# Writing the window mask into the scores by eight products in 64 x 32 tiles

**Trace summary.** The page is one execution under the profiler, slowest core; times in us unless marked ns, Lnnn a source line. Parts: engine busy times, 40 slices in busy tenths (PEclk is TensorE's granted clock), DMA queues, the critical chain, the costliest instruction groups (busy, mean ns, idle before and its releaser), DMA issues. The chain is left out here.

```text
span 3935.9 us, 173961 instructions
## 1 busy us (share of the span) xinstructions
PE 3711.3 (94%) x65792; PEld 2529.8 (64%) x65792; DVE 3223.8 (82%) x6438; ACT 2892.6 (73%) x5873; POOL 3062.5 (78%) x3927
## 2 busy tenths in 40 slices
PE   4898998699999999999999999999999999999997
PEld 2344443377777777777777777777777777777775
DVE  7777776488888888888888888888888888888885
ACT  4466666477777777777777777777777777777774
POOL 4211111699999999999999999999999999999993
PEclk8798989899999999999999999999999999999998
DMA  2422220322222322223222223222232222222222
GB/s 77 74 37 38 30 34 1 90 67 64 64 64 64 92 64 64 64 64 92 64 64 64 64 73 83 64 64 64 64 92 64 64 64 64 75 64 64 64 65 55
DMA packets 176134, 250.64 MB, mean 64 GB/s; under 512 B 46726, under 2 KB 65796, under 8 KB 175108
## 3 DMA queue, kind: packets, MB, share of 16 engines
q1 hardware_dynamic: 176004, 248.94, 25.8%
HBM read 39.08 MB, written 8.39 MB: 12 GB/s over the span
## 5 line engine op out<-in xcount | busy, mean ns | idle before, releaser
L1059 PE MATMUL w_ring<-w_wqkv,w_xs 128*128 (+1 forms) x2304 | 1154.9, 604 | 22.9 <-DMA w_scales<-in_L_ffn_k_scale 19.3
L1450 POOL TENSOR_TENSOR w_qr<-w_raw,w_tc 128x512 f32<-128x512 f32 x384 | 489.3, 1274 | 164.7 <-PE w_ring L1079 159.1
L1464 POOL TENSOR_TENSOR w_qr<-w_qr,w_qrot 128x512 f32<-128x512 f32 x384 | 572.3, 1490 | 0.0
L1059 PEld LDWEIGHTS w_ring<-w_wqkv,w_xs 128*128 128x128 f32 x2304 | 378.5, 191 | 188.7 <-issue 162.1
L1457 POOL TENSOR_TENSOR w_qrot<-w_raw,w_tc 128x512 f32<-128x512 f32 x384 | 485.9, 1276 | 0.0
L653 DVE TENSOR_REDUCE a_row_max<-a_ring 128x1 f32<-128x512 f32 (+3 forms) x608 | 366.6, 655 | 123.6 <-PE a_ring L480 65.8
L622 POOL TENSOR_SCALAR_AFFINE_SELECT a_probs<-a_probs 128x512 f32<-128x512 f32 x128 | 81.9, 640 | 461.2 <-ACT a_probs L587 461.2
L1135 PEld LDWEIGHTS w_ring<-w_pts,w_vw 64*64 64x64 f32 x24576 | 378.3, 135 | 95.0 <-issue 95.0
L587 ACT ACTIVATE a_probs<-a_wide 128x512 f32<-128x512 f32 (+1 forms) x608 | 310.4, 581 | 159.7 <-PE a_wide L501 157.4
L1250 ACT ACTIVATE w_ksq<-w_ring 128x512 f32<-128x512 f32 x384 | 229.3, 597 | 266.6 <-PE w_ring L1059 266.6
L1135 PE MATMUL w_ring<-w_pts,w_vw 64*64 64x32 f32 x24576 | 400.0, 220 | 5.8 <-issue 4.2
(11 more groups left out here) (158 smaller groups left out, 8662.3 us busy)
## 6 DMA issues: line engine op xcount, KB each, us to landing
w_vw<-w_v SPq DMA_DIRECT2D x1152, 128.0 KB, 2.3
w_vw<-w_v SPq DMA_DIRECT2D x768, 64.0 KB, 2.0
a_q_stack<-q_parts SPq DMA_DIRECT2D x144, 64.0 KB
a_k_stack<-k_parts SPq DMA_DIRECT2D x144, 64.0 KB
w_wqkv<-in_L_ffn_Wqkv SPq DMA_DIRECT2D x6, 1536.0 KB, 6.1
q_parts<-ap_parts SPq DMA_DIRECT2D x8, 384.0 KB, 3.4
k_parts<-ap_parts SPq DMA_DIRECT2D x8, 384.0 KB, 3.5
w_wo<-in_L_ffn_Wo SPq DMA_DIRECT2D x12, 256.0 KB, 3.4
```

The costliest lines, as they stand in the source:

```text
L1059: nc.tensor.matmul(bank(what, i, u)[:], xs[u][:], rhs, start=True, stop=True).then_inc(done, 1)
L1450: nc.gpsimd.tensor_tensor(by_head(qr[i][:]), by_head(raw[i][:]), wide(table(u, Q_COS)), ALU.mult).then_inc(q_straight[i], 1)
L1464: nc.gpsimd.tensor_tensor(qr[i][:], qr[i][:], qrot[i][:], ALU.add).then_inc(q_added[i], 1)
```

**Old kernel.**

| what | value |
|---|---|
| time, median of 3 runs | 3942.09 us (3939.62 to 3942.71) |
| span of the profiled execution | 3935.9 us |
| PE busy | 3711.3 us (94%) |
| PE weight loads (PEld) busy | 2529.8 us (64%) |
| DVE busy | 3223.8 us (82%) |
| ACT busy | 2892.6 us (73%) |
| POOL busy | 3062.5 us (78%) |

**Task.**

```python
DIM, DEPTH, HEADS, DIM_HEAD, WINDOW, QK_SCALE = 128, 6, 16, 64, 32, 8.0   # x: (4, 1024, 128)
def local_attention(q, k, v):
    ...
    bq = q.reshape(b, h, nw, w, d)
    ...
    bk2, bv2 = (look(bk), look(bv))         # the window before, and this one: 64 keys
    ...
    mask = (it < jb) | (it > jb + w) | (jb == -1)
    sim = jnp.einsum('bhwie,bhwje->bhwij', bq, bk2) * QK_SCALE
    sim = jnp.where(mask, -jnp.finfo(sim.dtype).max, sim)
    attn = jax.nn.softmax(sim, -1)
    out = jnp.einsum('bhwij,bhwje->bhwie', attn, bv2)
for i in range(DEPTH):
    x = attn_layer(shift_tokens(x), Wqkv[i], q_scale[i], k_scale[i], Wo[i]) + x
    x = ffn_layer(shift_tokens(x), ln_g[i], ln_b[i], W1[i], b1[i], W2[i], b2[i]) + x
```

**Modification.** The mask table in SBUF becomes one [128 x 512] tile: in each half of 64 rows, rows 0 to 31 hold the mask of a window, rows 32 to 63 the one that hides the window before the first. A selector of 64 rows x 32 columns (an identity of 32, with the lower 32 rows zero in `sel`, an identity in `sel_first` for the first block of a sequence) picks them. Each of the eight 64 x 32 tiles of the scores (`w`, `e`) gets one product of 512 columns. A step on ACT, `choose_rows`, writes `sel_first` for each pair. On PE the register values for the waits are made ahead of them, and one wait is added.

```diff
@@ setup of the constants, ACT
-                nc.scalar.copy(ident_bf[:], t.ident[:])
+                nc.scalar.copy(mask_bf[:].rearrange("p (j k) -> p j k", j=8), masks[:, MASK].unsqueeze(1).broadcast_to([P, 8, WIN]))
+                nc.scalar.copy(sel_both[:], masks[:, SEL])
+                nc.scalar.activation(sel[:], masks[:, SEL], ACT.Copy, scale=masks[:, ROWS + 1:ROWS + 2])
                 for n in range(PAIRS_B):
-                    nc.scalar.copy(mask_bf[:, n, :].rearrange("p (j k) -> p j k", j=8),
-                                   masks[:, min(n, 1), :].unsqueeze(1).broadcast_to([P, 8, WIN]))
+                    at = ROWS + min(n, 1)
+                    nc.scalar.copy(first[:, n:n + 1], masks[:, at:at + 1])
@@ scores, PE
+                hold(pe, r + 1, *[bank_before("sc", e, u, r)[1] for e in range(2)])
+                fixed_wait(pe)
                 for e in range(2):
                     bank_free(pe, "sc", e, u, r)
-                slot = r % PAIRS_B if u == 0 else 1
-                for e in range(2):
-                    nc.tensor.matmul(bank("sc", e, u)[:], ident_bf[:], mask_bf[:, bass.ds(slot, 1), :].rearrange("p s n -> p (s n)"),
-                                     start=True, stop=False, skip_group_check=True)
+                if u == 0:
+                    wait(pe, sel_ready, r + 1)
+                for w in range(4):
+                    for e in range(2):
+                        d = slice(HD * e, HD * (e + 1))
+                        chosen = sel_first if u == 0 and w == 0 else sel
+                        nc.tensor.matmul(bank("sc", e, u)[BAND * w:BAND * (w + 1), :], chosen[d, :], mask_bf[d, :],
+                                         start=True, stop=False, skip_group_check=True)
                 hold(pe, 2 * r + (u + 1))
                 fixed_wait(pe)
@@ ACT
+            def choose_rows(r):
+
+                if outside(r):
+                    return
+                chunk(act, scored, r, 0, back=2)
+                nc.scalar.activation(sel_first[:], sel_both[:], ACT.Copy, scale=first[:, bass.ds(r % PAIRS_B, 1)]).then_inc(sel_ready, 1)
+
@@ body of ACT's loop
                 exps(pair - 2, 1, 1)
+                choose_rows(pair - 1)
                 build_xs(pair, 0)
```

More of the change, by code:

```diff
@@ L744, in windowed @@
         rope_tab = sb("rope_tab", [P, S // P, 4 * HD])
-        mask_bf = sb("mask_bf", [P, PAIRS_B, 512], BF16)
-        ident_bf = sb("ident_bf", [P, P], BF16)
+        mask_bf = sb("mask_bf", [P, 512], BF16)
+        sel = sb("sel", [P, BAND], BF16)
+        sel_both = sb("sel_both", [P, BAND], BF16)
+        sel_first = sb("sel_first", [P, BAND], BF16)
+        first = sb("first", [P, PAIRS_B])
         tiny = sb("tiny", [P, 2 * HEADS])
@@ L811, in windowed @@
                                                              two("q_stored"))
+        sel_ready = sem("sel_ready")
         scored, maxed, shifted, exped, summed = sem("scored"), two("maxed"), two("shifted"), two("exped"), two("summed")
@@ L826, in windowed @@
         with ExitStack() as pre, nc.Block() as block:
-            masks = pre.enter_context(nc.sbuf_tensor("w_masks", [P, 2, WIN], F32))
+            masks = pre.enter_context(nc.sbuf_tensor("w_masks", [P, WIN + BAND + 2], F32))
+            MASK, SEL, ROWS = slice(0, WIN), slice(WIN, WIN + BAND), WIN + BAND
             @block.sync
@@ L1822, in shape_constants @@
     seen = (j >= i % BAND) & (j <= i % BAND + BAND)
-    seen_first = seen & ((i >= BAND) | (j >= BAND))
-    masks = np.stack([np.where(m, f(0.0), f(MASKED)) for m in (seen_first, seen)], 1).astype(f)
+    row = i % WIN
+    mask = np.where(row < BAND, np.where(seen, f(0.0), f(MASKED)), np.where(j < BAND, f(MASKED), f(0.0)))
+    rows = np.concatenate([np.ones((P, 1)), np.where(row < BAND, 1.0, 0.0)], 1)
+    masks = np.concatenate([mask, np.where(i % BAND == np.arange(BAND)[None, :], 1.0, 0.0), rows], 1).astype(f)
     later = np.where(np.arange(P)[None, :] > np.arange(P)[:, None], f(MASKED), f(0.0)).astype(f)
```

**Forecast.** PE was taken to bound the layers (493.63 of 500 us busy). Saving 0.2 us in each of 192 blocks gives 38 us; less a tenth for waits on DVE, about -35 us: 3907 us, range 3884 to 3943.

**After the run.** New time over old: 0.9956, so close to no change.

| | before | changed |
|---|---|---|
| time, median | 3940.99 us (3939.62 to 3942.71, 4 runs) | 3922.02 us (3919.23 to 3929.32, 4 runs) |
| ratio | | 0.9956, 95% interval 0.9944 to 0.9969 |
| span of the profiled execution | 3935.9 us | 3927.6 us |

The account below looks back on a forecast made before the run.

Parts of the forecast that it names:

- the side that was called likely: The whole kernel: faster by over 0.2%, given 0.75, against 0.13 for within 0.2% and 0.12 for slower.
- PE bounds the layers: In the layers PE is busy 493.63 of 500 us, so what leaves its queue there shortens the span.
- All eight products overlap: Mask products of a block, in eight different tiles: the mask streams in 0.22 us plus a short ramp.
- products on the same rows: Rival at the mask: four products reading the same 64 rows stream in turn, 0.88 us, +84 us, 4026 us; slower had 0.12.
- the count of five at once: Rival at the mask: five tiles together, as in the scores, 0.35 us, gain only 17 us; no chance of its own.
- A score product follows as its tile comes free: Between mask and scores: each score product can start once its tile is free, after the mask's 0.22 us of streaming.
- the term of 0.2 us saved a block: Mask and scores on PE: overlapping mask products save 0.2 us in each of 192 blocks, 38 us.
- Wait and register value count as nothing: On PE: the mask slot's register choice goes, a wait and a register value come; counted as nothing.
- The extra ACT step is off the path: On ACT: the small added operation for each pair lies off the path; no size given.
- The drain moves ahead of the mask: Change from full array to tiles moves ahead of the mask, where at the loop's head PE already idles 0.14 us.
- the term of 0.1 us: Just before the scores: the change from the full array to tiles takes about 0.1 us.
- A tenth given to waits on DVE: In the layers: a tenth of the gain is lost to waits on DVE, leaving about -35 us.

**Why the prediction was right, and its gain too large.**

Forecast was 3907 us, 35 us less, on the ground that eight mask products in eight tiles overlap; measured were 3922 us, 19 us less (ratio 0.9956, 0.9944 to 0.9969), inside the range and on the side that was called likely. The main cause of the smaller gain is PE's queue: three semaphore instructions for waits long met, 0.106 us each, stand between the mask and the scores, and the short mask no longer covers them. With two waits in place of five there the kernel took 3888.8 us, 33 us less.

**PE bounds the layers: right.** Before the change PE was busy 493.63 of 500 us in a stretch of the layers, and what left its queue shortened the span: the stretches of PE's timeline around the mask and the scores of a pair's two blocks shrank by 0.224 us together, the pair itself by 0.225 us (32.819 to 32.594), and about 90 pairs run at that pace.

**All eight products overlap: right.** They take 0.41 us together, one 0.386, and a second set of eight put behind them started 0.22 us after the first. Neither rival came true: products on the same rows did not stream one after another (which was to give 4026 us), and the count of five at once, taken from the scores, did not limit these.

**A score product follows as its tile comes free, 0.22 us after the mask: this step failed,** and with it the term of 0.2 us saved a block was mis-sized: 0.112 us a block came (0.225 a pair). The interval from mask to scores fell from 0.533 to 0.495 us in the first block of a pair and from 0.535 to 0.383 in the second. The array was ready after 0.215 us, as runs with fewer waits there showed. PE's queue was not: the scores wait for five semaphores that have all been met, and three semaphore instructions 0.106 us apart carry them; in the first block of a pair a register operation of 0.11 us stands ahead of them too. Two full products of 0.43 us had covered them; a mask of 0.22 us no longer does. With two waits in place of five the interval was 0.238 and 0.215 us and the kernel took 3888.8 us, 52 us less than before, so that the array alone would have given more than the 35 us of the forecast; the same two waits in the kernel before changed nothing (3939.8 us); and a second set of mask products cost 0.065 us a pair behind the five waits and 0.389 behind the two. That the scores wait for the mask products to retire was tried by that second set too, and is wrong.

**Wait and register value count as nothing: wrong in its parts, nearly right in sum.** The register that chose the mask slot had cost 0.16 us a pair at the head of the loop (with a fixed slot the kernel before took 3921.0 us). The new wait on the selector gave about as much back: 0.105 us a pair for its instruction and 0.09 us more between mask and scores, 16 us in all (3905.7 us without it), against the 19 us of the register. The extra ACT step is off the path, as was said: without it nothing more was gained (3905.3 us).

**The drain moves ahead of the mask:** in the second block the stretch ahead of the mask grew by 0.045 us, and in the first it fell by 0.060, to which the register operation and the wait above contributed. The Trainium skill, "TensorEngine Tiling (Array Packing)", Key Properties, says that a change of tiling mode drains the array; no run here parts that from the other terms ahead of the mask. Behind it the term of 0.1 us is borne out: before, the scores started 0.309 us after the second full product (0.215 us of streaming and 0.094 more), and 0.215 us after the tile products where few waits stood between.

**A tenth given to waits on DVE: not there.** The pair kept all of the 0.224 us. Such a loss appeared only at 32.15 us a pair, where taking another 0.105 us a pair from PE moved the time from 3888.8 only to 3886.7 us and POOL was busy 476 of 500 us.

**What to carry to other kernels.**

When an operation is made shorter, ask what its time had been covering: here three semaphore instructions of 0.106 us each, all for waits long met, took the larger part of the gain (33 of 52 us) and showed in the profile only as "issue" idle time of the weight loads. Waits on semaphores of one in-order engine can be folded into the last of them; it is worth nothing while long products hide them (3939.8 against 3940.7 us) and 33 us once they do not. Here nothing ran beside a wait or a register operation at the head of the loop body, and each cost its full 0.1 to 0.17 us an iteration.

**What the runs showed of the hardware.**

- Eight bf16 products of 512 columns in eight 64 x 32 tiles start 0.003 us apart and leave the array after 0.215 us (a second set, or the scores, started then), the time of one, though four of them read the same 64 rows.
The queue runs ahead beside transposes (five waits moved there cost 0.00 us) but did not at the head of the loop body (the same waits cost 0.43 us, with the register value for them; the first queue instruction started 0.455 us after the last pass ahead of it). That the loop's branch holds it there is likely and not shown.
- The Trainium skill, "Perfetto Trace Analysis", Identifying Dependency Chains, says that semaphore instructions may be inserted ahead of one that waits on several engines; the trace shows them, three for five waits, and their price.
- Taking one such instruction away ahead of the mask also shortened the interval behind it by 0.045 us in both blocks, and leaving the mask out lengthened one gap between queue instructions from 0.11 to 0.26 us. Neither is explained.
